# Six medium tables instead of three summed on the chip, spread over the steps, and half of the small tables' row sums moved to TensorE

### What does this kernel compute?

```python
s = jnp.stack([tbl_f[ids[:, f]] for f in range(39)], axis=1).sum(-1)   # 2048 samples x 39 fields, rows of 64
z = s[:, ROW] * s[:, COL]                                  # all 741 pairs of fields
h = jnp.concatenate([z, dense_ctx], axis=1)                # 757 wide
h = jnp.maximum(h @ W_top1 + b_top1, 0.0)                  # 512
h = jnp.maximum(h @ W_top2 + b_top2, 0.0)                  # 256
y = h @ W_top3                                             # 2048 x 1
```

### What was edited?

Six medium tables instead of three are summed on the chip, from chunks 1, 2, 3, 3, 4 and 5 on, and the gathers of those samples go away (116 instead of 140). The order of "late" steps is gone: chunk 0 has a first step of its own, with most of the one-hot blocks of the medium tables woven in, and every other step is a steady one. Table 0 is summed before step 0, table 1 in step 0, tables 2 and 3 in step 1, table 4 in step 2, table 5 in step 3: one piece each at three places inside a step and the rest behind its last cut. Of the 8 groups of small tables VectorE sums four; the other four come in transposed, and TensorE sums them with 16 matmuls each against two columns of ones. All one-hot blocks of the small groups are now made by ScalarE. The diff is cut to its core; lines with "..." mark what is left out.

```diff
-MPITCH = 128
-DENSE_FROM = [1, 2, 3]
+MPITCH = 102
+MID_AT = 1024 - MPITCH
+DENSE_FROM = [1, 2, 3, 3, 4, 5]
 NM = len(DENSE_FROM)
 MCENTER = 64
 GATHERED = MEDIUM + BIG
 NGAT = len(GATHERED)
 ORDER = SMALL + GATHERED
 NL = NS + NM
-PIECES = ((0, 17), (17, 33), (33, 49))
+PIECES = ((0, 17), (17, 33), (33, 49), (49, 66), (66, 82), (82, 98))
 NP = len(PIECES)
+SUM_IN = {0: (1,), 1: (2, 3), 2: (4,), 3: (5,)}
...
+DVE_GROUPS = 4
+LOAD_ORDER = [0, 1, 4, 2, 5, 3, 6, 7]
...
+NSUM = SMALL_AT + DVE_GROUPS * R
+HOT_BANKS = 6
+EARLY_BLOCKS = 6
...
-        med_in = [low, stage]
+        med_in = [low, low, stage, low, stage, low][:NM]
...
-            for g, (q, n, first, used) in enumerate(GROUPS):
-                if g >= RING:
-                    sp.wait_ge(rows_used, g - RING + 1)
-                at = (first - len(A_FIELDS)) * q
-                src = rows_a[g, :, :] if g < NGA else rows_b[at:at + used, :]
-                sp.dma_start(rows[0:used, g % RING, :], src).then_inc(ld_rows[g], 16)
+            sp.dma_start(onehot_w[:, :, :], c_onehot).then_inc(ld_onehot, 16)
+            for n, g in enumerate(LOAD_ORDER):
+                if n >= RING:
+                    before = LOAD_ORDER[n - RING]
+                    if before < DVE_GROUPS:
+                        sp.wait_ge(rows_used, before + 1)
+                    else:
+                        sp.wait_ge(rows_summed, before - DVE_GROUPS + 1)
+                used = GROUPS[g][-1]
+                if g < DVE_GROUPS:
+                    sp.dma_start(rows[:, n % RING, :], rows_d[g, :, :]).then_inc(ld_rows[g], 16)
+                else:
+                    sp.dma_start(rows[:, n % RING, 0:R // 2 * used],
+                                 rows_p[g - DVE_GROUPS, :, 0:R // 2 * used]).then_inc(ld_rows[g], 16)
...
             for m in range(NM):
-                if m == 0:
-                    sp.wait_ge(rows_used, NG)
-                elif m == 1:
+                if m == 2:
                     sp.wait_ge(w_lo_ready, NZ + 1)
-                else:
-                    sp.wait_ge(med_used, 2 * NP * (m - 1))
+                elif m:
+                    sp.wait_ge(med_used, NP * (1 if m == 1 else m - 1))
...
+            def medium_hot(n):
+                m, lo, hi = MBLOCKS[n]
+                bank = (QB * NG + n) % HOT_BANKS if n < EARLY_BLOCKS else B_H2
                 act.wait_ge(mbcast_ready, n + 1)
-                nc.scalar.activation(mhot[:, mhot_at(m, lo):mhot_at(m, hi)], ps[:, n % DVE_HOT, 0:hi - lo], ACT.Relu,
+                nc.scalar.activation(mhot[:, mhot_at(m, lo):mhot_at(m, hi)], ps[:, bank, 0:hi - lo], ACT.Relu,
                                      bias=bias_m).then_inc(mhot_ready, 1)
+            for n in range(EARLY_BLOCKS):
+                medium_hot(n)
...
             parts_by_field(0)
+            left = iter(range(EARLY_BLOCKS, NMB))
             for k in range(NZ):
                 row_factor(0, k)
                 round_products(0, k)
+                for _, n in zip(range(k + 2), left):
+                    medium_hot(n)
+            for n in left:
+                medium_hot(n)
...
-            def hot_small(b, g):
-                q, n, first, used = GROUPS[g]
-                bias = part_c[0:used, BIAS_A:BIAS_A + 1] if g < NGA else part_c[0:used, BIAS_B:BIAS_B + 1]
-                dve.wait_ge(bcast_ready, b * NG + g + 1)
-                nc.vector.tensor_scalar(hot[0:used, g, b * 512:(b + 1) * 512], ps[0:used, g, :], bias, 0.0,
...
-                    cut_groups(0, NG_FIRST, [(0, NG_FIRST, FPG_A, MASK_A)])
-            dve.wait_ge(rows_used, NG)
-            cut_groups(NG_FIRST, NG, [(NG_FIRST, NGA, FPG_A, MASK_A), (NGA, NG, FPG_B, MASK_B)])
+            dve.wait_ge(rows_used, DVE_GROUPS)
+            cut_groups(sums[:, SMALL_AT:NSUM], 0, DVE_GROUPS, [(0, DVE_GROUPS, FPG_A, MASK_A)])
+            medium_bits()
+            cut_summed(DVE_GROUPS, NG - 1, [(DVE_GROUPS, NGA, FPG_A, MASK_A), (NGA, NG - 1, FPG_B, MASK_B)])
+            cut_summed(NG - 1, NG, [(NG - 1, NG, GROUPS[-1][1], MASK_B)])
...
             def sum_piece(m, piece):
-                i, part = divmod(piece, NP)
-                lo, hi = (i * MH + x for x in PIECES[part])
-                if part == 0:
-                    dve.wait_ge(ld_med[2 * m + i], 16)
+                lo, hi = PIECES[piece]
+                dve.wait_ge(ld_med[2 * m + lo // MH], 16)
                 nc.vector.tensor_reduce(sums[:, m * MR + lo:m * MR + hi],
-                                        med_in[m % 2][:, lo * DIM:hi * DIM].rearrange("p (r d) -> p r d", d=DIM),
+                                        med_in[m][:, lo * DIM:hi * DIM].rearrange("p (r d) -> p r d", d=DIM),
                                         AX.X, ALU.add).then_inc(med_used, 1)
-            def cut_medium(m):
-                dve.wait_ge(med_used, 2 * NP * (m + 1))
-                cut_columns(m * MR, (m + 1) * MR).then_inc(med_cut, 1)
-            def tables_in(c, pieces):
-                for m, piece in pieces:
-                    sum_piece(m, piece)
-                    if piece == 2 * NP - 1:
-                        cut_medium(m)
-            def pick_next(c):
-                pick_levels(c, 0, 0, 7)
-                pick_out(c, 0)
-                sum_gathered(c)
-                pick_levels(c, 1, 0, 7)
-                pick_out(c, 1)
-                cut_step_sums(c)
-            def late_step(c):
-                pieces = [(m, p) for m in range(NM) if DENSE_FROM[m] == c + 1 for p in range(2 * NP)]
+                if piece == NP - 1:
+                    dve.wait_ge(med_used, NP * (m + 1))
+                    cut_columns(sums[:, m * MR:(m + 1) * MR], m * MR, (m + 1) * MR).then_inc(med_cut, 1)
+            def step(c, final=False):
+                pieces = iter([(m, p) for m in SUM_IN.get(c, ()) for p in range(NP)])
+                def some(n):
+                    for _, (m, p) in zip(range(n), pieces):
+                        sum_piece(m, p)
                 if c:
                     hidden_rest(c - 1)
-                else:
-                    weights_rest(0)
-                    dve.wait_ge(ld_small_w, 16 * NSW)
-                for k in range(NZ):
-                    products(c, k)
-                    if c == 0:
-                        weights_rest(k + 1)
-                    else:
-                        tables_in(c, pieces[k:k + 1])
-                    products_rest(c, k)
-                tables_in(c, pieces[NZ if c else 0:])
-                pick_next(c + 1)
-            def step(c, final=False):
-                hidden_rest(c - 1)
+                if c % 2:
+                    small_bits((c + 1) // 2)
+                    dve.wait_ge(bits_ready, 2 + (c + 1) // 2)
                 pick_levels(c + 1, 0, 0, 1)
                 products(c, 0)
                 pick_levels(c + 1, 0, 1, 3)
@@ -660,28 +664,38 @@
                 pick_levels(c + 1, 0, 3, 7)
                 pick_out(c + 1, 0)
                 products(c, 1)
+                if c == 0:
+                    weights_rest(2)
+                some(1)
                 products_rest(c, 1)
+                some(1)
                 if not final:
                     sum_gathered(c + 1)
                 products(c, 2)
                 pick_levels(c + 1, 1, 0, 2)
                 products_rest(c, 2)
+                some(1)
                 pick_levels(c + 1, 1, 2, 7)
                 pick_out(c + 1, 1)
                 if final:
                     sum_gathered(c + 1)
+                if c == 0:
+                    weights_rest(3)
                 cut_step_sums(c + 1)
+                some(2 * NP)
             sum_gathered(0)
+            sum_piece(0, 0)
+            sum_piece(0, 1)
             pick_levels(0, 0, 0, 5, n=TPC)
             pick_out(0, 0, n=TPC)
             cut_step_sums(0)
-            for c in range(LATE_LOOKUPS):
-                late_step(c)
-            for c in range(LATE_LOOKUPS, CHUNKS - 1):
-                if c + 1 == CHUNKS // 2:
-                    small_bits(1)
-                    dve.wait_ge(bits_ready, 3)
+            dve.wait_ge(ld_small_w, 16 * NSW)
+            weights_rest(0)
+            weights_rest(1)
+            for piece in range(2, NP):
+                sum_piece(0, piece)
+            for c in range(CHUNKS - 1):
                 step(c, final=c == CHUNKS - 2)
             hidden_rest(CHUNKS - 2)
             for k in range(NZ):
...
+            def medium_hot(n):
+                m, lo, hi = MBLOCKS[n]
+                at = QB * NG + n
+                bank = at % HOT_BANKS if n < EARLY_BLOCKS else B_H2
+                if n < HOT_BANKS:
+                    pe.wait_ge(hot_ready, at - HOT_BANKS + 1)
+                if n >= EARLY_BLOCKS:
+                    pe.wait_ge(mhot_ready, n)
+                nc.tensor.matmul(ps[:, bank, 0:hi - lo], onehot_w[0:QK, NG + m, :], quot[:, lo:hi],
                                  start=True, stop=True).then_inc(mbcast_ready, 1)
```

(184 more changed lines are left out.)

48 lines of the change are left out of this document (9 added, 39 removed).

### Where does the old version spend its time?

How to read it: one execution, slowest core, us unless ns; L and a number is a source line. 1 busy time by engine, 2 the same in 40 slices (tenths; PEclk the granted TensorE clock), 3 DMA queues, 4 the chain that set the end, 5 groups by cost and what they waited for, 6 DMA issues and landing times.

```text
span 247.7 us, 3822 instructions
## 1 busy us (share of the span) xinstructions
PE 170.7 (69%) x1478; PEld 151.9 (61%) x1478; DVE 164.0 (66%) x403; ACT 75.1 (30%) x152; POOL 141.1 (57%) x144
## 2 busy tenths in 40 slices
PE   0000965464498253997449942999999999998992
PEld 0000311144197252987439832999999999998991
DVE  2008899997639667576777768867776786685420
ACT  0000994366322001331014310242442523424511
POOL 5778787777878417771277705777777777100000
PEclk9999999999569655699779999799999999999998
DMA  6931579999815993131011300114122141000000
GB/s 201 378 115 40 200 251 208 217 385 327 310 24 199 394 399 116 27 21 14 5 28 29 22 5 11 29 29 27 28 25 33 26 22 30 13 1 3 0 0 0
DMA packets 9425, 25.97 MB, mean 105 GB/s; under 512 B 4624, under 2 KB 4880, under 8 KB 7504
## 3 DMA queue, kind: packets, MB, share of 16 engines
q1 hardware_dynamic: 4176, 20.44, 24.3%
q0 software_dynamic: 4480, 4.60, 12.0%
q10 hardware_dynamic: 752, 0.70, 0.9%
HBM read 25.72 MB, written 0.01 MB: 104 GB/s over the span
## 4 chain that ended last, share of the span: by engine, by line
PE 55%; DVE 29%; DMA 7%; ACT 4%; issue 2%; SPq 0%; DVEq 0%; ACTq 0%
PE ps L776 22%; PE ps L794 10%; PE ps L723 10%; DMA stage<-ids_field 7%; DVE sums L614 6%; PE ps L761 5%; DVE ps L540 4%; DVE sums L446 4%; PE ps L804 3%; PE ps L731 3%; ACT mhot L321 2%; DVE ps L532 2%; PE ps L703 2%; DVE hot L432 2%; DVE z_last L425 1%
## 5 line engine op out<-in xcount | busy, mean ns | idle before, releaser
L291 POOL DMA_INDIRECT grows<-gathered,ids_g x140 | 140.9, 1007 | 69.8 <-issue 41.5
L776 PE MATMUL ps<-z_hi,w_hi 128*128 128x256 f32 x192 | 56.8, 296 | 2.5 <-DVE z_lo L596 1.7
L776 PE MATMUL ps<-z_lo,w_hi 128*128 128x256 f32 x192 | 55.1, 287 | 0.0
L776 PE MATMUL ps<-z_hi,w_lo 128*128 128x256 f32 x192 | 55.0, 287 | 0.0
L776 PEld LDWEIGHTS ps<-z_hi,w_hi 128*128 128x128 f32 x192 | 37.7, 196 | 3.6 <-DVE z_lo L596 1.5
L703 PE MATMUL ps<-z_last,onehot_w 95*128 95x512 f16 (+2 forms) x32 | 15.1, 638 | 32.8 <-DVE z_last L425 24.3
L776 PEld LDWEIGHTS ps<-z_lo,w_hi 128*128 128x128 f32 x192 | 37.7, 196 | 0.0
L776 PEld LDWEIGHTS ps<-z_hi,w_lo 128*128 128x128 f32 x192 | 37.6, 196 | 0.0
L703 PEld LDWEIGHTS ps<-z_last,onehot_w 95*128 95x128 f16 (+2 forms) x32 | 4.6, 157 | 42.8 <-issue 27.7
L723 PE MATMUL ps<-blocks,hot 128*128 128x128 bf16 (+2 forms) x384 | 27.6, 243 | 2.0 <-ACT mhot L321 2.0
L723 PEld LDWEIGHTS ps<-blocks,hot 128*128 128x128 bf16 (+2 forms) x384 | 26.4, 116 | 2.9 <-issue 2.9
(11 more groups left out here) (66 smaller groups left out, 253.0 us busy)
## 6 DMA issues: line engine op xcount, KB each, us to landing
low<-medium SPq DMA_DIRECT2D x4, 1568.0 KB, 11.3
low<-rows_a SPq DMA_DIRECT2D x5, 1024.0 KB, 21.0
stage<-medium SPq DMA_DIRECT2D x2, 1568.0 KB, 8.6
grows<-gathered,ids_g POOLq DMA_INDIRECT x140
low<-rows_b SPq DMA_DIRECT2D x2, 960.0 KB, 7.9
stage<-w SPq DMA_DIRECT2D x1, 1536.0 KB
low<-rows_b SPq DMA_DIRECT2D x1, 640.0 KB, 6.4
stage<-w SPq DMA_DIRECT2D x1, 512.0 KB
```

What stands on the lines that cost most here:

```text
L291: nc.gpsimd.indirect_dma_start(out=grows[:, c % SLOTS, t, j, :], out_offset=None, in_=gathered[j], in_offset=bass.IndirectOffsetOnAxis(ap= ...
L776: ins = nc.tensor.matmul(ps[:, B_H1 + m // 2, m % 2 * CHUNK:(m % 2 + 1) * CHUNK], w[0:n, kc, to], v[0:n, kc, :], start=kc == 0 and m % 2 = ...
```

### What were the times without the change?

| | before |
|---|---|
| median of 3 runs | 250.07 us (250.01 to 252.29) |
| the profiled execution's time | 249.5 us |
| its span in the trace | 247.7 us |
| TensorE busy | 170.7 us (69%) |
| VectorE busy | 164.0 us (66%) |
| ScalarE busy | 75.1 us (30%) |
| GpSimd busy | 141.1 us (57%), 140 gathers |
| DMA | 25.97 MB |

### What happened to the run time?

The edit cost 5.7% of the run time.

| | before | after |
|---|---|---|
| median of the runs that were compared | 251.18 us | 265.31 us (265.0 to 266.53) |
| ratio to before, 95% interval | | 1.0568 [1.0488, 1.0649] |
| span of the profiled execution | 247.7 us | 263.6 us |

What follows compares the result with a forecast made beforehand. It took TensorE to bound steady steps and VectorE to set the pace before 154.73 us. Step 4's look-up stayed at 173, so 250.1 + 2.3 for the later look-ups gave about 252 us, between 244 and 260.

Steps and rivals of the forecast that it cites:

- the look-up of chunk 1: The look-up after step 0's start; the prediction put it at 68 us, with step 0 at 59.
- Half the groups' sums leave VectorE: Before step 0: four 2.29 us row sums and eight 0.74 us hot passes leave VectorE; step 0 at 59, not 62.72.
- TensorE doesn't set these steps: Steps 0 to 3: the prediction said TensorE and GpSimd, with 24 gathers fewer, don't set them.
- One, two, one and one tables: Steps 0 to 3: tables add 40 us of VectorE on 13 each; steps put at 24.5, 32, 24 and 24.5 us.
- 3 us of waits in a step: Steps 0 to 3: about 3 us of waits left in each, included in the forecast step times.
- Three more tables in each later look-up: From step 4 on: nine matmuls take 0.39 us, so 0.78 a step and 2.3 us over three steps.
- The steady order gains nothing: Up to step 4: its look-up was put at 173, where it was before (173.30), so no gain from the order.
- GpSimd doesn't set the steps: Steps 0 to 3: GpSimd, with 24 gathers fewer, was said not to set them.
- 3.9 us to give: Steady step: VectorE busy 13.0 us, idle 3.9; the faster side had pieces fill this in all four steps, giving 244 us.

### Why was the prediction wrong?

The prediction was 252 us (244 to 260), near no change; measured were 265.3. Of the 13 us between them 10.1 lie ahead of the look-up of chunk 1, which came at 78.1 instead of 68, and 2.6 in the steps 0 to 3 behind it.

**The main cause of the slowdown is the three further medium tables on VectorE.** With five of the eight medium tables gathered again, as before, and everything else as changed, the kernel took 247.07 us instead of 265.31: 18.2 us, more than the whole loss of 14.1. In the steps and the look-ups behind them it was 23.6 us less; 5.7 were lost again at the start, because the field ids, whose load opens the kernel, land some 6 us later with three tables. That it is the sums on VectorE was shown for two of the steps: with the sums of the three further tables cut to one row a piece, and their loads, look-ups and picks kept, steps 1 and 3 fell by 6.0 and 5.8 us, of the 7.0 and 7.2 that went with the tables. For step 2 it isn't shown, because in that run a late store held it up. The second cause is TensorE's row sums: with VectorE summing all groups, and six tables, it took 258.71, 6.6 less. With both undone it took 239.45, so what is left of the change, the new order of the steps with the hot passes on ScalarE (the passes that make the one-hot blocks of the small tables), is worth 11.7 us against 251.2; no run parts these two. From there the tables add 19.3 with VectorE's sums and TensorE's sums then 6.6, or TensorE's sums first 7.6 and the tables then 18.2; as successive differences either pair makes up the 265.3.

**Half the groups' sums leave VectorE, so that step 0 (the step of chunk 0) begins at 59: this step failed.** I took some 14 us from VectorE (four sums of 2.29 us and eight passes of 0.74 make 15.1), put no price on what TensorE takes over, and said outright that TensorE doesn't set these steps. Step 0 began at 70.2. The trace after the change has the four groups in the chain with 6.62, 6.21, 6.21 and 4.15 us, where VectorE needs 2.29 for one, and the first table's load waits for the last of them. With one matmul of sixteen left in each group step 0 began at 58.9 and the kernel took 252.7, which is the prediction; but that agreement is in part luck, because the field ids landed 6.3 us earlier than before, which I hadn't foreseen either.

**One, two, one and one tables make the steps 0 to 3 take 24.5, 32, 24 and 24.5 us: held but for step 0.** Measured were 29.0, 31.1, 23.3 and 24.2. A table's sums lengthen its step by most of their time: with one table fewer in each, steps 1, 2 and 3 fell by 7.0, 3.8 and 7.2 us. With the sums cut to one row a piece step 1 fell by 6.0 us for 6.1 us of VectorE. Of the 4.5 us more in step 0, some 2 were the medium tables' one-hot blocks, which I had not priced: they ended at 106.98, VectorE's work on table 1 at 105.5, and with the blocks moved ahead the step took 27.0. It also took 27.2 with the blocks in place, in the run that cut the later tables' sums; there TensorE's matmuls ahead of the blocks ran at a granted clock of 1.00 instead of 0.63. The rest is waits: VectorE was busy for 21.4 of the 27.2, and the forecast had allowed 3 us of waits in a step, not 5.8.

**Three more tables in each later look-up cost 2.3 us: right for the look-ups, too small for the stretch.** From the look-up of chunk 5, which opens step 4, to the end it took 77.9 instead of 74.4 us, 3.5 more. A look-up of six tables took 0.79 us at a granted clock of 1.00, instead of 0.39 for three, as forecast, and step 5 grew by 0.78. Step 4 grew by 2.4: its first two look-ups stood behind TensorE's wait of 4.47 us and took 1.63 and 2.10 us at a granted clock of 0.54, where at 1.00 they take 0.79 and 1.18.

**"The steady order gains nothing": right only as a net.** With the hot passes on ScalarE it gains 11.7 us with three tables and all row sums on VectorE. Step 0 even begins later there, at 69.2 instead of 62.7, but the look-up that opens step 4 comes at 163.1 instead of 173.3. From step 3 on a step without a table's sums takes 16.9 us with TensorE busy throughout, where in the old order TensorE was busy for 13.15 of the 21 us from 143 to 164, between VectorE's sums and picks. The tables then take more than that: a step that had 13 us of VectorE beside 17 of TensorE gets 7 to 14 us of sums on top, and changes its bound.

**GpSimd doesn't set the steps: held.** 24 gathers fewer bought nothing there: with 140 gathers, steps without a table's sums took 16.9 us with TensorE busy throughout.

### What carries over to other kernels?

Before work is moved onto an engine that looks idle, price it there, and at the place where it will stand: 2.29 us of a reduction on VectorE became 6.2 us of small matmuls on TensorE, ahead of everything that waited for them. And work on the engine with slack is free only up to that slack: here a step had 3.9 us to give and was handed 7 to 14. A change of many parts is judged part by part: here the new order with the hot passes on ScalarE was worth 4.65%, and the further tables and TensorE's row sums hid it.

### What did the runs show of the hardware?

**A load of fewer rows took longer.** The field ids are loaded with one row per field, 8 KB each. With 31 rows the load took 17.95 us in the chain of the kernel before and 17.88 and 16.98 in the two runs with three tables; with 34 rows, and 10% more bytes, it took 11.61 to 11.79 in the kernel after the change and in three of the other runs with six tables (the chain of the fourth doesn't show when it landed). The chain of the run with three tables and TensorE's sums begins with it:

```profile
1.18 17.88 DMA stage<-ids_field
```

The Trainium skill, page "DMA: Bandwidth & Descriptors", section "Why a DMA increments its semaphore by 16 and not by 1", says that a transfer is spread over the largest number of engines up to 16 that divides the size of the slowest dimension on both of its sides; that would be one for 31 rows and two for 34. The packet records of the traces agree, up to 4 us, before other packets of 8 KB mix in: with 31 rows they follow one another (at 2.10, 2.46, 3.36 and 3.71 us in the run with three tables and TensorE's sums), and with 34 they run two at a time (at 2.08 and 2.10, 2.92 and 2.93, 3.22 and 3.24 us in the kernel after the change). What share of the 6 us this makes is not shown apart, because other loads run beside it and differ a little too. So six tables also won some 6 us at the start, which no run with three tables had.

**Plain f32 matmuls of two columns took longer than split ones of 256.** Each of the 16 matmuls of a group shows as two records, and 32 of them took 6.21 us, 0.194 each, at a granted clock of 1.00, while 24 matmuls of 256 columns in the layers' split form took 2.88 us, 0.120 each, in a steady step at the same granted clock. So it isn't the columns that cost; that the weight loads set the pace is likely, but no run shows it. Groups of the kernel after the change, shapes kept apart (busy us, mean ns of one, then idle time before):

```profile
L758 PEld LDWEIGHTS ps<-blocks,hot 128*128 128x128 bf16 x240 | 18.9, 119 | 2.1 <-issue 2.1
...
L735 PEld LDWEIGHTS ps<-pair,low 128*128 128x128 f32 x32 | 7.0, 332 | 0.1
```

A load of 128 plain f32 weights took 332 ns, one of bf16 119, and one of the split fp32r matmuls 199. The Trainium skill, page "TensorE: Matmul & The Clock Gate", section "Weight-path perf modes — Fast Weight Load (FWL) and DoubleRow", states that the fast weight load is used for 128 weights of a type other than FP32; the two rows agree with that in direction. Since the loads of the split form lie between them, the type's width alone doesn't give the time.

**A store of 1 KB took 17.33 us** where it was issued behind the loads of two tables of 3.1 MB each, in the run that summed only one row of each piece of the three further tables; the median of such stores in the kernel after the change is 2.8 us.
